# A graph attention layer on one core: column terms in the bank additions, pair totals on GpSimd, a rebuilt setup, and the penalty of four tiles on VectorE

## The chip, the cores and the metric

The kernel runs on one core of one Trainium2 chip. The metric is the device time of one launch in microseconds; beside it stands one execution that was recorded by the hardware profiler. PE is TensorE, DVE is VectorE, ACT is ScalarE, POOL is GpSimd, SP is SyncE, which here only issues DMAs.

## What is computed

8192 nodes with 256 features; `adj` is a dense 8192 x 8192 matrix, most of whose entries are zero. There are H = 8 heads of D = 32 features each, and every entry of `adj` above zero is an edge.

```python
h = (x @ W.T).reshape(n, H, D)            # x: relu of the normalised input
s_src = einsum('nhd,hd->nh', h, a_src);  s_dst = einsum('nhd,hd->nh', h, a_dst)
attn = s_src[:, None, :] + s_dst[None, :, :]
attn = attn + adj_matrix[:, :, None] * We[:, 0] + be
attn = where(adj_matrix > 0, attn, -inf)
attn = softmax(leaky_relu(attn, 0.2), axis=1)
h_out = einsum('ijh,jhd->ihd', attn, h).reshape(n, H * D)
return h_out + x @ Wr.T + br              # and the input is added outside
```

## The kernel before, in words

**Setup.** The whole of `x` (64 tiles of 128 rows) is loaded into SBUF. VectorE takes the statistics of all 64 tiles (`bn_stats`, L683), then a loop handles one tile at a time: ScalarE normalises it (L495), TensorE turns it (L968) and projects it (L976, L979, L982), ScalarE copies the projection out of PSUM (L501), and VectorE makes a table row for every node (L697 to L716), in which each head's features are already multiplied by an exponential of the node's column term. SP stores the tables in HBM. After the loop the row terms are read back, split into three bf16 parts (L739 to L747), stored and read again.

**Main loop.** The output is made in 16 blocks of 512 target nodes (i), and each block goes over 64 tiles of 128 source nodes (j). One tile of one block is a round, so there are 1024 rounds. In a round:

- GpSimd makes the penalty of the tile (L431: -2^100 where `adj` is not above zero) and adds it to `adj` in place (L433). `adj` arrives four tiles at a time.
- TensorE turns the tile into one of four PSUM banks V (L1003, four 128 x 128 transposes), and ScalarE keeps a scaled copy and the scaled magnitude in SBUF (L537, L538).
- For each of the 8 heads TensorE adds the head's row term to the bank (L1016, from `drow`, the three bf16 parts), and VectorE makes the score from the bank (L785, one instruction of 128 x 512 a head). The next head's row term goes into the same bank once VectorE has read it. A round does heads 0 to 2 of its own tile, 3 to 5 of the tile before and 6 and 7 of the one before that, in slots 0 to 7, so that three banks take turns.
- ScalarE takes the exponential of one head of two tiles at once (L544, 128 x 1024).
- TensorE multiplies the exponentials with the head's features (L1024, into the banks NUM) and with the table's two columns for the totals (L1029, into DEN). Numerators and totals of two heads stand in four different groups of 32 columns of the array and run side by side. An fp32 matmul shows as two instructions in the trace.

At the end of a block the sums are copied out, turned and divided, and the residual is added. Each engine's order is written out by hand: `one_round` and `two_rounds` on TensorE say between which row additions a piece of the sums stands. All waits are semaphores: TensorE's row addition waits for `e_ready` (a score was made), VectorE's score for `v_ready` (a row was added), ScalarE's exponential for `e_ready`, and TensorE's sums for `p_ready` (an exponential was taken). This is how a row is added before:

```python
for n, (at, h, half) in enumerate(tiles):
    rows = slice(n * D, n * D + D)
    mm(V[at % 4][:, :], sel[rows, h, :], drow[rows, half, :], ...).then_inc(v_ready, 2 // len(tiles))
```

Two rows of two tiles use 32 different rows of the array each, and run side by side.

Of the kernel before, what the change touches and what calls it, by code (L numbers as in the profile page):

```python
# [4 lines left out]
F32 = mybir.dt.float32  # L5
# [7 lines left out]
P = 128  # L13
# [4 lines left out]
EPS = 1e-5  # L18
# [9 lines left out]
HW = D + 3  # L28
HX = H * HW + 2 * H
# [3 lines left out]
T_TOP, T_DEEP = 20.0, 80.0  # L33
LIMIT = 512.0
G = P // D
NS = 3 * H
FREE0 = 16
PREP0 = 8


def gat_layer(nc, x, adj, W, We, be, a_src, a_dst, Wr, br, out):
    ctx = ExitStack()
    with ctx:
# [7 lines left out]
        plain_dram = nc.dram_tensor("plain_dram", [N, C], F32).ap()  # L51
        resid_dram = nc.dram_tensor("resid_dram", [N, C], F32).ap()
        ssrc_dram = nc.dram_tensor("ssrc_dram", [H, N], F32).ap()
        split_dram = nc.dram_tensor("split_dram", [3, H, N], BF16).ap()

        work = sb("work", [P, 8192])
        ps = sb("ps", [P, H, 4, IB])
        pen = sb("pen", [P, 2, NI, P])
        drow = sb("drow", [P, 2, IB], BF16)
        sel = sb("sel", [P, H, P], BF16)  # L60
# [12 lines left out]
        unit_col = sb("unit_col", [P, 3])  # L73
        eye = sb("eye", [P, P])
        zeros = sb("zeros", [P, 512], BF16)
        plain = sb("plain", [P, C])
# [5 lines left out]
        w_inv = sb("w_inv", [P, H])  # L82
        w_cut = sb("w_cut", [P, H])
        w_fac = sb("w_fac", [P, H])
# [3 lines left out]
        tmax = sb("tmax", [P, H])  # L88
        tmin = sb("tmin", [P, H])
        smin = sb("smin", [P, H])  # L90
        smax = sb("smax", [P, H])
        ends = sb("ends", [P, 4 * H])
        ends_all = sb("ends_all", [P, 4 * H])
        slope_t = sb("slope_t", [P, H])
        high_p = sb("high_p", [P, H])
        high_n = sb("high_n", [P, H])
        reach = sb("reach", [P, H])
        reach_top = sb("reach_top", [P, 1])
        mag_top = sb("mag_top", [P, 1])
        shift = sb("shift", [P, H])  # L100

        raw = work[:, 0:4096].rearrange("p (s n j) -> p s n j", s=2, n=NI)
        tbl = work[:, 4096:8192].rearrange("p (t a i) -> p t a i", t=4, a=2)
# [7 lines left out]
        used = [0]  # L111

        def part(n):
            used[0] += n
            assert used[0] <= 8192
            return work[:, used[0] - n:used[0]]

        wsb = part(2 * CK * C).rearrange("p (m o k) -> p m o k", m=2, o=CK)
        amat = part(CK * 2 * H).rearrange("p (o m) -> p o m", o=CK)
        acol = part(CK * 2).rearrange("p (o m) -> p o m", o=CK)  # L120
        wall = part(CK * (2 * C + 2 * H)).rearrange("p (k n) -> p k n", k=CK)
# [3 lines left out]
        w_col = part(1)  # L125
        w_col_abs = part(1)
        w_col_mag = part(1)
        w_col_sgn = part(1)
        w_col_inv = part(1)
# [4 lines left out]
        xn = part(2 * C).rearrange("p (s c) -> p s c", s=2)  # L134
        xb = part(2 * C).rearrange("p (s c) -> p s c", s=2)
        hnT = part(2 * CK * P).rearrange("p (s k i) -> p s k i", s=2, k=CK)
        tt = part(2 * H).rearrange("p (s h) -> p s h", s=2)
        tf = part(2 * H).rearrange("p (s h) -> p s h", s=2)
        et = part(2 * H).rearrange("p (s h) -> p s h", s=2)
        tab = part(2 * HX).rearrange("p (s n) -> p s n", s=2)  # L140
        hp = part(2 * (C + 2 * H)).rearrange("p (s c) -> p s c", s=2)
        rs = part(2 * C).rearrange("p (s c) -> p s c", s=2)
        ssT = part(2 * P).rearrange("p (s c) -> p s c", s=2)
        split_in = ps[:, 0, 0, :]
        split_mid = ps[:, 0, 1, :]
        split_low = ps[:, 0, 2, :]
        split_bf = sb("split_bf", [P, 3, 512], BF16)
# [6 lines left out]
        flip, projA, projB = banks[0:2], banks[2:4], banks[4:6]  # L154

# [4 lines left out]
        tab_zero = sem("tab_zero")  # L160
        sel_step = sem("sel_step")
# [8 lines left out]
        aggr_done = sem("aggr_done")  # L170
        rstd_done = sem("rstd_done")
# [3 lines left out]
        xn_free = sem("xn_free")  # L175
# [3 lines left out]
        proj_read = sem("proj_read")  # L179
        t_ready = sem("t_ready")  # L180
        tf_ready = sem("tf_ready")
        et_ready = sem("et_ready")
        tab_ready = sem("tab_ready")
        hp_ready = sem("hp_ready")
        hp_stored = sem("hp_stored")
        stored = sem("stored")
        smax_step = sem("smax_step")
# [4 lines left out]
        split_here = sem("split_here")  # L192
        split_step = sem("split_step")
        split_ready = sem("split_ready")
        split_stored = sem("split_stored")
# [4 lines left out]
        drow_zero = sem("drow_zero")  # L200
        pen_ready = sem("pen_ready")
        mask_step = sem("mask_step")
# [6 lines left out]
        p_free = sem("p_free")  # L209
# [16 lines left out]
        exact_plain = sem("exact_plain")  # L226
# [34 lines left out]
        def _(sp):  # L261
# [7 lines left out]
            sp.dma_start(w_col[0:H, :], We).then_inc(small_here, 16)  # L269
# [7 lines left out]
            with sp.Fori(0, T // 2) as it:  # L277
                for k in range(2):
                    t = it * 2 + k
                    sp.wait_ge(tab_ready, t + 1)  # L280
                    sp.dma_start(table_dram[bass.ds(t * P, P), :], tab[:, k, :]).then_inc(stored, 16)
                    sp.wait_ge(hp_ready, t + 1)
                    sp.dma_start(plain_dram[bass.ds(t * P, P), :], hp[:, k, 0:C]).then_inc(hp_stored, 16)
                    sp.dma_start(resid_dram[bass.ds(t * P, P), :], rs[:, k, :]).then_inc(stored, 16)
                    sp.dma_start(ssrc_dram[:, bass.ds(t * P, P)], ssT[0:H, k, :]).then_inc(stored, 16)
# [992 lines left out]
```

## Time and profile before

| what | value |
|---|---|
| median of 3 runs | 6450.35 us (6448.74 to 6451.58) |
| the profiled execution, its time | 6448.97 us |
| the profiled execution, its span | 6447.2 us |
| PE, DVE, ACT, POOL busy (share of the span) | 96%, 88%, 86%, 53% |
| mean granted TensorE clock | 0.993 of full speed |
| first and last score (L785) start at | 344.3 and 6424.6 us |

The span runs from the first to the last instruction. Matmuls are pipelined and their ends are modelled, so that a busy PE is not yet a PE at its peak; the spacing of its starts says more than its busy time.

### The profile page before, as it was taken

The page shows a single profiled execution, that of the slowest core. Times are in us where ns is not written, and L with a number is a line of the kernel's source. Part 1 is how long each engine was busy: PE and PEld are TensorE (multiplying, and loading weights), DVE is VectorE, ACT ScalarE, POOL GpSimd, SP SyncE. Part 2 cuts the span into 40 slices and gives each one's busy share as a digit, 9 for nine tenths or more (in the row PEclk, how much of TensorE's full clock was granted, in tenths as well). Part 3 has the DMA queues.
Part 4 walks back from the last instruction along what each step waited for, and adds up shares of the span by engine and source line. Part 5 has one row for each costly group of instructions (what it writes and reads, how often), then busy time and mean ns, then how long its engine had stood idle before and what let it go on. Part 6 is the DMA issues. An engine that isn't in the chain of part 4 may idle for free. (4 is left out here: it accounts for less than half of the span.)

```text
span 6447.2 us, 140766 instructions
## 1 busy us (share of the span) xinstructions
PE 6212.9 (96%) x46167; PEld 1570.1 (24%) x46167; DVE 5680.1 (88%) x9239; ACT 5528.9 (86%) x6490; POOL 3401.4 (53%) x2221
## 2 busy tenths in 40 slices
PE   5689999999999999999999999999999999999999
PEld 3422222222222222222222222222222222222222
DVE  4479998998999899898999989999899989999998
ACT  3479898898989889898998989899898988989897
POOL 2155555555555555555555555555555555555553
PEclk9989999999999999999999999999999999999999
DMA  3222222222222222222222222222222222222222
GB/s 124 96 84 72 70 72 77 73 79 63 72 79 72 72 69 79 72 70 71 72 79 71 79 65 72 79 71 79 65 79 71 72 71 72 79 71 72 73 70 61
DMA packets 332356, 481.10 MB, mean 75 GB/s; under 512 B 17896, under 2 KB 200472, under 8 KB 332184
## 3 DMA queue, kind: packets, MB, share of 16 engines
q1 hardware_dynamic: 332184, 478.80, 25.5%
q8 instruction: 108, 1.77, 0.1%
q14 instruction: 64, 0.52, 0.0%
HBM read 443.21 MB, written 35.52 MB: 74 GB/s over the span
## 5 line engine op out<-in xcount | busy, mean ns | idle before, releaser
L785 DVE SCALAR_TENSOR_TENSOR ps<-bank,table,work 128x512 f32<-128x512 f32 x8192 | 5505.3, 743 | 568.0 <-PE bank L1016 561.7
L544 ACT ACTIVATE ps<-ps,shift 128x1024 f32<-128x1024 f32 x4096 | 4427.2, 1145 | 395.5 <-DVE ps L785 394.2
L1024 PE MATMUL bank<-ps,table 128*32 128x512 f32 x16384 | 4342.1, 606 | 5.7 <-ACT ps L544 5.6
L1029 PE MATMUL bank<-ps,table 128*2 128x512 f32 x16384 | 4240.4, 593 | 0.0
L431 POOL TENSOR_SCALAR pen<-work 128x512 f32<-128x512 f32 x1025 | 1969.6, 1922 | 2643.4 <-DMA work<-in_adj_dram 2563.5
L1016 PE MATMUL bank<-drow,sel 32*128 32x512 bf16 x8192 | 1597.3, 386 | 62.0 <-DVE ps L785 39.0
L433 POOL TENSOR_TENSOR work<-work,pen 128x512 f32<-128x512 f32 x1025 | 1313.5, 1281 | 85.4
L1016 PEld LDWEIGHTS bank<-drow,sel 32*128 32x128 bf16 x8192 | 386.5, 91 | 3492.2 <-DVE ps L785 3421.1
L537 ACT ACTIVATE work<-bank 128x512 f32<-128x512 f32 x1025 | 604.4, 590 | 318.6 <-PE bank L1003 318.6
L1024 PEld LDWEIGHTS bank<-ps,table 128*32 128x32 f32 x16384 | 601.3, 108 | 871.7 <-issue 746.9
L1003 PE MATMUL bank<-eye,work 128*128 128x128 f32 x4100 | 676.5, 288 | 23.7 <-POOL work L433 18.4
L538 ACT ACTIVATE work<-bank 128x512 f32<-128x512 f32 x1025 | 606.1, 591 | 0.0
L1003 PEld LDWEIGHTS bank<-eye,work 128*128 128x128 f32 x4100 | 431.6, 141 | 259.5 <-issue 237.2
L1029 PEld LDWEIGHTS bank<-ps,table 128*2 128x2 f32 x16384 | 391.9, 82 | 41.4 <-issue 41.4
L407 POOL TENSOR_TENSOR work<-ps,work 128x256 f32<-128x256 f32 x64 | 46.5, 727 | 240.2 <-DVEq L719 234.2
L976 PE MATMUL bank<-work 128*128 128x272 f32 x256 | 74.9, 415 | 58.9 <-ACT work L506 58.9
L706 DVE TENSOR_SCALAR work<-bank,work 8x128 f32<-8x128 f32 x64 | 21.8, 341 | 106.5 <-DMA ssrc_dram<-work 106.5
L506 ACT ACTIVATE work<-bank 128x256 f32<-128x256 f32 x64 | 24.6, 385 | 78.7 <-DVEq L719 78.3
L968 PE MATMUL bank<-eye,work 128*128 128x128 f32 x128 | 28.2, 305 | 50.4 <-ACT work L495 50.4
L979 PE MATMUL bank<-work 128*128 128x256 f32 x256 | 66.6, 383 | 0.0
L697 DVE TENSOR_TENSOR work<-work,be_all 128x8 f32<-128x8 f32 x64 | 14.3, 223 | 57.0 <-ACT work L501 56.9
L976 PEld LDWEIGHTS bank<-work 128*128 128x128 f32 x256 | 43.9, 191 | 77.3 <-DVEq L719 71.4
(117 smaller groups left out, 600.6 us busy)
## 6 DMA issues: line engine op xcount, KB each, us to landing
work<-in_adj_dram SPq DMA_DIRECT2D x257, 1024.0 KB, 5.3
table<-table_dram SPq DMA_DIRECT2D x512, 296.0 KB, 2.9
table_dram<-work SPq DMA_DIRECT2D x64, 148.0 KB
ps<-in_x_dram SPq DMA_DIRECT2D x8, 1024.0 KB, 11.9
plain_dram<-work SPq DMA_DIRECT2D x64, 128.0 KB, 1.7
resid_dram<-work SPq DMA_DIRECT2D x64, 128.0 KB
resid<-resid_dram SPq DMA_DIRECT2D x16, 512.0 KB, 5.1
out_dram<-result SPq DMA_DIRECT2D x16, 512.0 KB, 4.1
```

What stands on the lines that cost most here:

```text
L431: gp.tensor_scalar(pen[:, at % 2], tile, 0.0, -BIG, ALU.is_le, ALU.mult).then_inc(pen_ready, 1)
L433: gp.tensor_tensor(tile, tile, pen[:, at % 2], ALU.add).then_inc(masked, 1)
L537: nc.scalar.activation(tbl[:, at, 0, :], V[at][:, :], ACT.Copy, scale=-SLOPE / (1.0 - SLOPE))
L538: nc.scalar.activation(tbl[:, at, 1, :], V[at][:, :], ACT.Abs, scale=1.0 / (1.0 - SLOPE))\
L544: nc.scalar.activation(ps[:, h, 2 * two:2 * two + 2, :], ps[:, h, 2 * two:2 * two + 2, :], ACT.Exp, bias=shift[:, h:h + 1], scale=scales[h ...
L785: v.scalar_tensor_tensor(ps[:, h, at % 4, :], V[at % 4][:, :], table[:, at // 2, at % 2, H * HW + h:H * HW + h + 1], tbl[:, at % 4, bass.d ...
L976: mm(projA[k][:, 0:C + 2 * H], hnT[:, k, c, :], wall[:, c, 0:C + 2 * H], start=(c == 0), stop=(c == CK - 1))
L979: mm(projB[k][:, 0:C], hnT[:, k, c, :], wall[:, c, C + 2 * H:], start=(c == 0), stop=(c == CK - 1))
L1003: ins = mm(bank[:, c * P:(c + 1) * P], raw[:, at // 4, c, at % 4 * P:(at % 4 + 1) * P], eye[:, :], start=(c == 0), stop=False, is_transpos ...
L1016: mm(V[at % 4][:, :], sel[rows, h, :], drow[rows, half, :], start=False, stop=False, skip_group_check=True).then_inc(v_ready, 2 // len(tiles))
L1024: mm(NUM[h // G][g:g + D, :], table[:, u, j, h * HW:h * HW + D], ps[:, h, 2 * (u % 2) + j, :], start=(j == 0 and h in fresh), stop=False, ...
L1029: ins = mm(DEN[g:g + 2, :], table[:, u, j, c:c + 2], ps[:, h, 2 * (u % 2) + j, :], start=(j == 0 and h in fresh and h < G), stop=False, sk ...
```

## The change

**Column terms.** `drow` gets rows of ones and `sel` three rows of column terms for each tile (bf16 parts, loaded by SP with the tile's table), so that the addition that brings the row term brings the column term too. The table holds plain features, and the totals no longer need a column of the table. A row addition uses all 128 rows of the array now and is cut into four matmuls of 32 columns, one in each column group, where it was one matmul of 128 columns on 32 rows.

**Pair totals.** For the heads in places 4 to 7, GpSimd adds the exponentials of the two tiles of a pair (`add_pairs`, 128 x 2048), and TensorE takes their totals once a pair instead of once a tile. `PLACE` reorders the heads in `ps` so that four numerators, or four totals, run side by side.

**Penalty.** GpSimd's L431 is gone. VectorE makes the penalty of four tiles in one instruction (128 x 2048), after slot 4 in every fourth round; GpSimd's `mask` adds it for four tiles at once.

**Setup.** The 64 tiles are written out instead of a loop, with four buffers where there were two, statistics by groups of 8 tiles, stores by quarters of 16 tiles, and the shift is worked out after the first two rounds.

The pieces of the diff stand in this order: SP's load of a pair of tiles, GpSimd's mask and pair addition, VectorE's penalty and its place among the scores, TensorE's row addition and its order in a round, and VectorE's part of the setup.

```diff
+            def load_pair(pair, u, s):
+
+                sp.wait_ge(rest_summed, u * 2 + (REST0 - 4))
+                sp.dma_start(table[:, s], table_dram[bass.ds(pair * 2 * P, 2 * P), :]
                              .rearrange("(n p) c -> p n c", p=P)).then_inc(table_here[s], 16)
+                sp.dma_start(sel[NS:KR, s], col_dram[:, bass.ds(pair * 2, 2)]).then_inc(table_here[s], 16)
...
-                tile = raw[:, at // 4, :, at % 4 * P:(at % 4 + 1) * P]
-                gp.tensor_scalar(pen[:, at % 2], tile, 0.0, -BIG, ALU.is_le, ALU.mult).then_inc(pen_ready, 1)
-                gp.wait_ge(pen_ready, t + 1)
-                gp.tensor_tensor(tile, tile, pen[:, at % 2], ALU.add).then_inc(masked, 1)
...
+            def mask(t, s):
+                gp.wait_ge(pen_ready, t + 4)
+                gp.tensor_tensor(raw[:, s], raw[:, s], pen[:, :, :], ALU.add).then_inc(masked, 4)
...
+            def add_pairs(r, s, first=False):
+
+                v = (s + 1) % 2
+                lo, hi = (5, 7) if first else (4, 8)
+                gp.wait_ge(p_ready, r * 4 + 8)
+                gp.wait_ge(pairs_summed, r + (PAIR0 - 2))
+                gp.tensor_tensor(dsum[:, s % 2, lo - 4:hi - 4, :], ps[:, lo:hi, 2 * v, :], ps[:, lo:hi, 2 * v + 1, :],
+                                 ALU.add).then_inc(paired, 2)
+
+            def eight(r, first=False, final=False):
+
+                for n in range(2):
+                    add_pairs(r + 4 * n, 2 * n, first and n == 0)
+                    add_pairs(r + 4 * n + 2, 2 * n + 1)
+                    if not (final and n == 1):
+                        mask(r + 4 * n + 8, n)
...
+            def penalise(t, s):
+
+                dve.wait_ge(adj_here[s], t * 2 + (16 - 8 * s))
+                dve.wait_ge(masked, t)
+                v.tensor_scalar(pen[:, :, :], raw[:, s], 0.0, -BIG, ALU.is_le, ALU.mult).then_inc(pen_ready, 4)
...
+                    score(r, 4, 4, (i - 1) % 8, r * 8 + 5)
                 else:
                     no_score(r, 4)
+                if i % 4 == 0 and new and (two_old or i):
+                    penalise(r + 4, 1 - i // 4)
                 if two_old:
+                    score(r, 5, 7, (i - 2) % 8, r * 8 + 6)
...
+            def add_row(at, h, half):
+
+                for g in range(G):
+                    cols = slice(g * D, (g + 1) * D)
+                    ins = mm(V[at % 4][cols, :], sel[:, at // 2, at % 2, h, cols], drow[:, half, :],
+                             start=False, stop=False, skip_group_check=True)
+                ins.then_inc(v_ready, 1)
+
+            def next_row(r, k, at, h, half):
+
+                pe.wait_ge(e_ready, r * 8 + (k + 1))
+                add_row(at % 8, h, half)
...
                 pe.wait_ge(kept, r + 1)
...
+                add_row(i, 0, half)
                 if not begin:
+                    pe.wait_ge(e_ready, r * 8 - 2)
                 prepare(r + 1, (i + 1) % 8)
...
+                    next_row(r - 1, 6, i - 1, 3, of_one)
...
                 late()
...
+                    next_row(r - 1, 7, i - 2, 6, of_two)
...
                 b()
+                next_row(r, 0, i, 1, half)
...
+                    next_row(r, 1, i - 1, 4, of_one)
...
                 c()
...
+                    next_row(r, 2, i - 2, 7, of_two)
...
+                next_row(r, 3, i, 2, half)
                 d()
...
+                    next_row(r, 4, i - 1, 5, of_one)
...
+            def rest(t):
+                dve.wait_ge(proj_done, t + 1)
+                v.tensor_copy(logits[:, :, t, :], projB[t % 2][:, 0:2 * H].rearrange("p (m h) -> p m h", m=2))
+                dve.wait_ge(xb_ready, t + 1)
+                if t >= 4:
+                    dve.wait_ge(rs_stored[t % 4], 16 * (t // 4))
+                v.tensor_tensor(rs[:, t % 4, :], projB[t % 2][:, 2 * H:C + 2 * H], xb[:, t % 4, :], ALU.add).then_inc(rs_ready, 1)
```

On TensorE this is the beginning of a round of the first block before (`bank<-drow,sel` is a double row addition, `bank<-eye,work` the turning, `bank<-ps,table` a group of two numerators and two totals):

```order
L1016 MATMUL bank<-drow,sel 128x512 x2
L1003 MATMUL bank<-eye,work 128x128 x4
L1024 MATMUL bank<-ps,table 32x512 x2
L1029 MATMUL bank<-ps,table 2x512 x2
L1016 MATMUL bank<-drow,sel 128x512 x2
L1024 MATMUL bank<-ps,table 32x512 x2
L1029 MATMUL bank<-ps,table 2x512 x2
L1016 MATMUL bank<-drow,sel 128x512 x2
```

Behind these stand one more group of sums, the next double row addition and a last group of sums. A round so has four double row additions, four groups of four sums and one turning.

After the change an even round begins like this on TensorE (`bank<-ps,unit_col` is a group of four totals of one tile):

```order
L1132 MATMUL bank<-drow,sel 32x512 x4
L1290 ISA
L1119 MATMUL bank<-eye,raw 128x128 x4
L1138 ISA
L1132 MATMUL bank<-drow,sel 32x512 x4
L1144 MATMUL bank<-ps,table 32x512 x4
L1138 REGISTER_ALU
L1132 MATMUL bank<-drow,sel 32x512 x4
L1149 MATMUL bank<-ps,unit_col 8x512 x4
```

Rows are added one at a time, in four pieces, each with a wait of its own: 16 groups of row additions in a pair of rounds, seven groups of sums (four in the even round, three in the odd one) and two turnings.

On VectorE the penalty stands behind the fifth score of every fourth round:

```order
L873 SCALAR_TENSOR_TENSOR ps<-bank,table,work 128x512
L872 REGISTER_ALU
L873 SCALAR_TENSOR_TENSOR ps<-bank,table,work 128x512
L902 ISA
L904 TENSOR_SCALAR pen<-raw 128x2048
L872 REGISTER_ALU
L873 SCALAR_TENSOR_TENSOR ps<-bank,table,work 128x512
```

Before, only L785 and its register instructions stood there. On GpSimd the loop of eight rounds holds now:

```order
L481 TENSOR_TENSOR work<-ps 128x2048
L436 REGISTER_ALU
L437 TENSOR_TENSOR raw<-raw,pen 128x2048
L479 ISA
L480 REGISTER_ALU
L481 TENSOR_TENSOR work<-ps 128x2048
```

L481 is `add_pairs`, L437 is `mask`: two pair additions, one mask, where there were eight times L431 and L433.

## Rows read from the trace of the kernel before

**Rows 1.** The page: span and busy engines, two groups of instructions.
```profile
span 6447.2 us, 140766 instructions
PE 6212.9 (96%) x46167; PEld 1570.1 (24%) x46167; DVE 5680.1 (88%) x9239; ACT 5528.9 (86%) x6490; POOL 3401.4 (53%) x2221
...
L431 POOL TENSOR_SCALAR pen<-work 128x512 f32<-128x512 f32 x1025 | 1969.6, 1922 | 2643.4 <-DMA work<-in_adj_dram 2563.5
```

**Rows 2.** Line L785: duration least, median, most (ns); first and last start (us).
```profile
L785 DVE SCALAR_TENSOR_TENSOR ps<-bank,table,work x8192: 652/743/754, 344.3 to 6424.6; 128x512 f32<-128x512 f32 x200
```

**Rows 3.** Timeline of DVE, two rounds: start, us, instruction, idle before.
```profile
2103.80 5.36 DVE L785 SCALAR_TENSOR_TENSOR ps<-bank,table,work 128x512 f32<-128x512 f32 x8 [0.44 <-PE bank L1016]
2109.60 2.73 DVE L785 SCALAR_TENSOR_TENSOR ps<-bank,table,work 128x512 f32<-128x512 f32 x4 [0.44 <-PE bank L1016]
```

**Rows 4.** Timeline of PE in one of these rounds.
```profile
2101.45 0.39 PE L1016 MATMUL bank<-drow,sel 32*128 32x512 bf16 x2
2101.77 0.66 PE L1003 MATMUL bank<-eye,work 128*128 128x128 f32 x4
2102.35 0.62 PE L1024 MATMUL bank<-ps,table 128*32 128x512 f32 x2
...
2102.81 0.60 PE L1024 MATMUL bank<-ps,table 128*32 128x512 f32 x2
2103.34 0.39 PE L1016 MATMUL bank<-drow,sel 32*128 32x512 bf16 x2
...
2104.64 0.39 PE L1016 MATMUL bank<-drow,sel 32*128 32x512 bf16 x2
```

**Rows 5.** Timeline of ACT in the same stretch.
```profile
2102.46 0.60 ACT L537 ACTIVATE work<-bank 128x512 f32<-128x512 f32 x1 [0.55 <-PE bank L1003]
...
2103.43 6.34 ACT L544 ACTIVATE ps<-ps,shift 128x1024 f32<-128x1024 f32 x6
2109.67 0.58 ACT L537 ACTIVATE work<-bank 128x512 f32<-128x512 f32 x1
```

**Rows 6.** Groups by shape, 2000 to 5000 us: a GpSimd addition of 1024 elements.
```profile
L423 POOL TENSOR_TENSOR result<-result,resid 128x1024 f32<-128x1024 f32 x8 | 19.1, 2387 | 0.0
```

**Rows 7.** Groups by shape, 322 to 345 us: DVE on SBUF operands alone.
```profile
L741 DVE TENSOR_TENSOR ps<-ps,split_bf 128x512 f32<-128x512 f32 x1 | 0.7, 691 | 0.0
L739 DVE CAST split_bf<-ps 128x512 bf16<-128x512 f32 x1 | 0.4, 427 | 5.3 <-DMA ps<-ssrc_dram 5.3
```

**Rows 8.** Timeline of the setup, 200 to 206 us.
```profile
201.03 0.73 POOL L407 TENSOR_TENSOR work<-ps,work 128x256 f32<-128x256 f32 x1 [3.54 <-DVEq L719]
...
201.42 1.16 PE L976 MATMUL bank<-work 128*128 128x272 f32 x4 [0.54 <-ACT work L506]
201.59 0.19 DVE L697 TENSOR_TENSOR work<-work,be_all 128x8 f32<-128x8 f32 x1 [0.80 <-ACT work L501]
...
202.41 1.03 PE L979 MATMUL bank<-work 128*128 128x256 f32 x4
...
203.91 0.44 PE L968 MATMUL bank<-eye,work 128*128 128x128 f32 x2
...
205.40 0.72 POOL L407 TENSOR_TENSOR work<-ps,work 128x256 f32<-128x256 f32 x1 [3.65 <-DVEq L719]
...
205.89 0.26 DVE L697 TENSOR_TENSOR work<-work,be_all 128x8 f32<-128x8 f32 x1 [0.80 <-ACT work L501]
```

**Rows 9.** Line L697 in the whole setup; columns as in Rows 2.
```profile
L697 DVE TENSOR_TENSOR work<-work,be_all x64: 168/192/267, 48.0 to 317.4; 128x8 f32<-128x8 f32 x64
```

**Rows 10.** Timeline of the setup's beginning: statistics, and the first projection.
```profile
11.92 7.99 DVE L683 BATCH_NORM_STATS2 work<-ps 128x6 f32<-128x256 f32 x24
...
42.86 2.15 PE L976 MATMUL bank<-work 128*128 128x272 f32 x4 [0.20 <-ACT work L506]
```

**Rows 11.** Timeline of PE: a row addition after idle time.
```profile
3759.98 0.39 PE L1016 MATMUL bank<-drow,sel 32*128 32x512 bf16 x2 [2.73 <-issue]
```

**Rows 12.** One window behind it: us, then PE, PEld, DVE, ACT, POOL busy, PEclk, DMA share, GB/s.
```profile
3760.00:3764.00 4.00, 4.00 (x20) 1.12 (x24) 0.80 (x2) 1.08 (x2) 3.83 (x3) 0.57 0.02 6
```

More of the change, by code:

```diff
@@ L557, in no_exp, with round_pair @@
                 act.sem_inc(p_ready, 1)
-            def round_pair(r, s, old=True, new=True, before=None):
-                this, prev = s % 2, (s - 1) % 2
+            def round_pair(r, s, old=True, new=True, before=None, first=False):
+                v = (s + 1) % 2
                 if new:
@@ L583, in round_pair @@
                 if new:
[L584 removed]
+                    exp(r, 11, 1, v)
                 else:
@@ L596, in block @@
                     round_pair(ib * T + 2 * s, s, old=not (first and s == 0),
-                               before=ib - 1 if s == 1 and not first else None)
+                               before=ib - 1 if s == 1 and not first else None, first=first and s == 0)
                 with act.Fori(1, OCTS) as o:
@@ new lines, in _ @@
+            variance(0)
+            norm(0)
+            variance(1)
+            for t in range(T):
+                rest(t)
+                if t % XT == 2 and t // XT + 1 < XL:
+                    norm(t // XT + 1)
+                if t % XT == 4 and t // XT + 2 < XL:
+                    variance(t // XT + 2)
+                for g in range(NQ):
+                    if t == g * QT + QT - 1:
+                        quarter(g)
+                    if g < NQ - 1 and t == g * QT + QT + 3:
+                        split(g)
@@ L824, in one_round @@
                 if one_old:
-                    score(r, 1, 3, (i - 1) % 8, r * 8 + 4, pair - 2 if not even else None)
+                    if not even:
+                        dve.wait_ge(first_summed, r + (FIRST0 - 1 - half_summed))
+                    score(r, 1, 3, (i - 1) % 8, r * 8 + 2)
                 else:
@@ L834, in one_round @@
                 if new:
-                    score(r, 3, 1, i, r * 8 + 6, pair - 4 if even else None)
+                    score(r, 3, 1, i, r * 8 + 4)
                 else:
@@ L846, in one_round @@
                 if new:
-                    score(r, 6, 2, i, r * 8 + 8, pair - 4 if even else None)
+                    score(r, 6, 2, i, r * 8 + 7)
                 else:
@@ L850, in one_round @@
                 if one_old:
-                    score(r, 7, 5, (i - 1) % 8, r * 8 + 10, pair if not even else None)
+                    score(r, 7, 5, (i - 1) % 8, r * 8 + 8)
                 else:
```

990 lines of the change are left out of this document (527 added, 463 removed).

## The prediction

> **What bounds the kernel now.** I read the page first: PE is busy for 96% of the span, VectorE for 88%, GpSimd for 53% [rows 1]. Busy shares don't say who waits for whom, so the next views are the timelines of a steady stretch. VectorE makes eight scores in a row and then waits 0.44 us for a row addition; from 2103.80 to 2109.60 that is a round of 5.80 us [rows 3]. Eight scores take 5.36 us, the last one 0.74 [rows 2, 3], so a score occupies VectorE for (5.36 - 0.74) / 7 = 0.66 us, and VectorE alone needs 8 x 0.66 = 5.28 us a round. PE has no gap: a double row addition and a group of sums come every 1.30 us, four times, and the turning takes 0.58 [rows 4]: 5.2 + 0.58 = 5.8. ScalarE needs two copies (0.97 together) and four exponentials of about 1.04 (6.34 for six) a round, 5.1 us [rows 5]. So PE sets the round, with VectorE 0.5 us and ScalarE 0.7 us behind it. Scores start from 344.3 to 6424.6 us [rows 2]; 1024 x 5.80 = 5939 of these 6080 us are steady rounds, 141 are lost at the sixteen block bounds and at the start; 23 follow. The setup is 344 us.
>
> **The sum and its own time.** Span = setup + 1024 rounds + 141 + 23. The span is 6447.2 [rows 1]; the profiled execution took 6449.0, 1.4 below the median of the runs, which is nothing here. I keep 141 and 23, since the block bounds keep their form: an own term for the new order there would be a guess.
>
> **Setup.** Before, the first projection starts at 42.9, though the statistics of the first 24 tiles are done at 19.9 [rows 10]; then a tile comes every 4.4 us (205.40 - 201.03) because with two buffers each engine waits for the next in a ring [rows 8]. After, the first tile needs the statistics of 8 tiles alone: about 21. PE's own work on a tile is the distance of its starts: 0.99 for one projection (201.42 to 202.41), about as much for the other, 0.44 for the turning [rows 8]: 2.4 us. Four buffers should let PE run at 2.4 to 3.5; I take 2.7, since VectorE's and ScalarE's pieces are shorter than that. 21 + 64 x 2.7 + 6 for the last quarter = 200 (bounds 180 and 250): 144 us gained.
>
> **PE in the main loop.** A row addition is 512 bf16 columns. Before, it takes 0.32 to the next kind of work [rows 4]; a group of sums is two passes of 512 fp32 columns, 0.46 from the first pass to the second, and 0.53 from the second pass to the next row addition [rows 4]. So about 0.1 us goes where the cut of the array changes. The Trainium skill has the same in "TensorEngine Tiling (Array Packing)", Key Properties: a change of tiling mode drains TensorE; by this the new row additions, cut in 32 columns like the sums, save it, and without it 18 changes a pair would add 1.8 us. I take 0.23 us for a row group (half of a pass; above, 0.32), 0.90 for a group of sums, 0.68 for a turning with its change. A pair of rounds: 16 x 0.23 + 7 x 0.90 + 2 x 0.68 = 11.3 us, before 11.6. PE gains next to nothing: one group of sums in eight is saved and eight row slots are added.
>
> **The new chain between PE and VectorE.** Every row is now added singly, and each waits for a score: from a row addition to its score 0.46 us (2103.34 to 2103.80) [rows 3, 4], from a score's start to the next row in its bank 0.74 [rows 2] + 0.06 for the handover = 0.80. Where the sums stand thick (six groups from the start of a pair to slot 3 of its second round) PE is late and VectorE waits: 11 x 0.23 + 2 x 0.68 + 6 x 0.90 = 9.3 to that row, then 0.46 + 0.80 + 0.23 + 0.90 + 0.23 = 2.6 over VectorE and back to the next pair: 11.9 us a pair where nothing else is in the way, and 10.6 if the waits vanish and VectorE alone counts.
>
> **The penalty on VectorE.** No such instruction was run before; the nearest rows are two on SBUF operands, 512 elements each: two inputs 691 ns, a cast with one input 427 ns [rows 7]. The difference, 264 ns, is half of 512 elements at one a cycle, so one-input work goes two elements at a time: 163 ns + 2048 x 0.515 = 1.22 us; at one at a time 2.27. It occupies VectorE 0.08 less (as 0.66 to 0.74): 1.14 or 2.19 us, every fourth round.
>
> **What it meets.** In the setup the small addition L697 lasts 168 ns at least, 192 in the median, 267 at most [rows 9]. The timeline shows why: it starts at 201.59 and 205.89, while GpSimd adds (201.03 to 201.76, 205.40 to 206.12), and ends at 201.78 and 206.15 [rows 8], 0.02 to 0.03 us behind GpSimd both times, whichever its start. So GpSimd's instruction held it up to its end. The penalty takes elements two at a time, and I expect it held in the same way. The Trainium skill says in "SBUF — State Buffer", Who interferes with whom, that VectorE in a two-port mode and GpSimd exclude each other for a whole instruction, and that one-input work outside that mode does not collide; the held additions agree, and for one input no run here shows it. By this rule the wait is the one below, and 0 if the penalty went one at a time.
>
> How long: a GpSimd addition takes 0.73 us for 256 elements [rows 8] and 2.39 for 1024 [rows 6], so 2.39 + 1024 x 0.00216 = 4.6 for 2048. The pair addition starts when the last exponential of the pair before is done. It follows the second turning of that pair, at 9 x 0.23 + 0.68 + 4 x 0.90 = 6.35, done at 7.1; the copies take 0.97, six exponentials 6.34 [rows 5]: 14.4, or 2.5 us into the next pair of 11.9. GpSimd is busy from 2.6 to 7.2. VectorE comes to the penalty at 3.17 (row 3) + 0.46 + 2 x 0.66 = 4.95. It waits 2.25 us, with bounds 0 and 4.6. Behind it stand scores 5 to 7, the second turning (it waits for score 5), hence the copies and exponentials.
>
> Four rounds: by VectorE alone 32 x 0.66 + 1.14 + 2.25 = 24.5 us. By the chain: 11.9 for the pair without a penalty, and for the other 7.2 + 1.14 + 0.80 = 9.1 to the turning, 0.58 + 2 x (0.23 + 0.90) to slot 3's row, 2.6: 14.6; sum 26.5. Before: 23.2. I take 24.8, near VectorE's own sum: while VectorE is held PE is free and draws level, and in the kernel before an order written out in the same way costs PE no gap [rows 4]; the chain has every handover at its worst. 256 x 24.8 + 200 + 141 + 23 = 6713, by the two ends 6636 and 7148. The forecast is 6710 us, slower by 4%.
>
> What costs nothing: GpSimd has 4.6 for the mask and 2 x 4.6 for pairs in 25 us (before 1.92 + 1.28 a round [rows 1]), so it stays free. ScalarE keeps its work, 20.5 of 25. The column terms' DMAs are 3 rows a pair on a queue with one table load a pair. The copies at block ends have one group of totals more, inside 141.
>
> **Rivals.**
> - *The penalty is not held* (this ends on the other side). VectorE alone: 21.1 + 1.14 = 22.2; the chain: 11.9 + 12.35 = 24.25. Time 6047 to 6572, faster below 23.7 us for four rounds, that is, if the penalty waits under 1.5 us by VectorE's account. For it: no one-input instruction is seen held before, and if the exponentials come earlier or later than reckoned the penalty misses the addition. I put its likeliest time near 6200, for the same reason as above: 22.7 for four rounds. Chance 0.38.
> - *One element at a time, not held*: 23.3 to 25.3, 6329 to 6841, likeliest near 6430. Against it: the casts. 0.10.
> - *Held, and TensorE's clock falls.* While VectorE is held PE runs dry for some 2 us. After 2.73 us without work [rows 11] the granted clock was 0.57 in the next 4 us [rows 12], near the half level of 1.2 GHz, which loses 0.43 x 4 = 1.7 us. At every fourth round that is 435 us: 7150. Against it: PE's gap here is shorter than 2.73. 0.08.
> - The forecast, held at full clock: 0.44, by itself 6640 to 7150.
>
> **The numbers.** 0.2%, 13 us, is about what can be told from no change. Faster: most of the first rival (0.33) and half of the second (0.05), 0.38; same 0.05, the parts of both around 6450; slower 0.57. The range is 6150 to 7150: it leaves out half of the fall of the clock, 0.04, and the part of the first rival next to VectorE's own sum, 0.12.
>
> **What would show it.** First score near 200 us; L904 of 1.2 us if free, 3 to 4 if held, ending with GpSimd's L481 plus 1.1; row groups 0.23 apart from the sums behind them; rounds in the pair without a penalty at 5.6 to 6.0. It is wrong if L904 is near 1.2 us throughout, or if GpSimd is the one that is held; then the loop goes at 5.6 to 5.9 a round and the setup decides.

## The result, and the profile after

The changed kernel takes 7386.0 us in the median of 4 runs (7381.7 to 7389.4), the kernel before 6451.0 beside it; the ratio is 1.145, 95% interval 1.143 to 1.147. The forecast was 6710 us with a range of 6150 to 7150: the sign is right, the size is not, and the time lies above the range. The profiled execution has a span of 7387.6 us, 940 more than before [rows 1].

The page after, with the span, the busy engines and two groups (busy time and mean ns of one, then idle time before them and what ended it):

```profile
span 7387.6 us, 183067 instructions
...
PE 6333.0 (86%) x66463; PEld 2249.9 (30%) x66463; DVE 6547.6 (89%) x8936; ACT 5541.9 (75%) x6404; POOL 3632.6 (49%) x928
...
L1119 PE MATMUL bank<-eye,raw 128*128 128x128 f32 x4100 | 739.8, 308 | 728.1 <-DVE ps L873 728.1
...
L904 DVE TENSOR_SCALAR pen<-raw 128x2048 f32<-128x2048 f32 x255 | 902.8, 3540 | 0.0
```

PE fell from 96% to 86% [rows 1]. It now stands idle for 728 us ahead of the turning L1119, waiting for a score: 728 / 256 = 2.84 us a penalty in the mean, where it had no gap in a steady round before [rows 4]. The penalty L904 occupies VectorE for 3.54 us in the mean. The two lines by themselves (least, median, most in ns; first and last start in us):

```profile
L904 DVE TENSOR_SCALAR pen<-raw x255: 1214/3737/3753, 213.3 to 7332.6; 128x2048 f32<-128x2048 f32 x128
...
L873 DVE SCALAR_TENSOR_TENSOR ps<-bank,table,work x8192: 654/741/754, 183.3 to 7364.8; 128x512 f32<-128x512 f32 x200
```

The shortest penalty lasts 1.21 us, the usual one 3.74. The first score starts at 183.3 instead of 344.3 [rows 2], so the setup gained 161 us, and the scores themselves are as long as before. The loop lost the rest. VectorE's timeline over four rounds shows where (start, duration, instruction, idle time before it):

```profile
3997.26 3.73 DVE L904 TENSOR_SCALAR pen<-raw 128x2048 f32<-128x2048 f32 x1
4000.92 3.37 DVE L873 SCALAR_TENSOR_TENSOR ps<-bank,table,work 128x512 f32<-128x512 f32 x5
4004.66 0.75 DVE L873 SCALAR_TENSOR_TENSOR ps<-bank,table,work 128x512 f32<-128x512 f32 x1 [0.37 <-PE bank L1132]
4006.66 5.36 DVE L873 SCALAR_TENSOR_TENSOR ps<-bank,table,work 128x512 f32<-128x512 f32 x8 [1.25 <-PE bank L1132]
4012.27 5.54 DVE L873 SCALAR_TENSOR_TENSOR ps<-bank,table,work 128x512 f32<-128x512 f32 x8 [0.26 <-PE bank L1132]
4018.13 5.36 DVE L873 SCALAR_TENSOR_TENSOR ps<-bank,table,work 128x512 f32<-128x512 f32 x8 [0.32 <-PE bank L1132]
4023.74 1.41 DVE L873 SCALAR_TENSOR_TENSOR ps<-bank,table,work 128x512 f32<-128x512 f32 x2 [0.25 <-PE bank L1132]
4025.07 3.74 DVE L904 TENSOR_SCALAR pen<-raw 128x2048 f32<-128x2048 f32 x1
```

From one penalty to the next it is 27.81 us here, 27.73 in the median, where four rounds took 4 x 5.80 = 23.2 before [rows 3]. Two rounds of the four go at their own pace (4006.66 to 4012.27 to 4018.13, 11.47 us). The loss lies in the other two: in the penalty's 3.7 us, and in VectorE's waits of 0.37 and 1.25 us for PE behind it. GpSimd at the second penalty:

```profile
4023.17 4.57 POOL L481 TENSOR_TENSOR work<-ps 128x2048 f32<-128x2048 f32 x1 [7.39 <-ACT ps L597]
```

The pair addition runs from 4023.17 to 4027.74. The penalty starts in it, at 4025.07, and ends at 4028.81, 1.07 us behind it. PE meanwhile:

```profile
4024.59 0.60 PE L1132 MATMUL bank<-drow,sel 128*32 128x512 bf16 x8
4025.02 1.03 PE L1144 MATMUL bank<-ps,table 128*32 128x512 f32 x8
4025.88 0.60 PE L1132 MATMUL bank<-drow,sel 128*32 128x512 bf16 x8
4029.53 0.66 PE L1119 MATMUL bank<-eye,raw 128*128 128x128 f32 x4 [3.04 <-DVE ps L873]
...
4030.58 1.93 PE L1144 MATMUL bank<-ps,table 128*32 128x512 f32 x8
```

It has nothing to do from about 4026.3 on (two row groups of 0.215 us, started at 4025.88) until score 5 lets the turning go at 4029.53. Behind that gap the same group of sums lasts 1.93 us instead of 1.03. Two windows of the same stretch (us, then PE, PEld, DVE, ACT and POOL busy, PEclk, DMA share, GB/s):

```profile
4026.30:4029.50 3.20, 0.19 (x4) 0.00 (x0) 3.20 (x3) 0.04 (x1) 1.97 (x2) 1.00 0.00 0
4029.50:4033.00 3.50, 3.47 (x24) 1.25 (x28) 2.63 (x5) 2.78 (x4) 3.50 (x1) 0.61 0.00 0
```

The granted clock was full until the end of the gap, and 0.61 in the 3.5 us behind it (the half level of 1.2 GHz for most of them). Its mean over the whole execution is 0.931, before 0.993.

### The profile page after: what moved, and what is told of

Same layout as the page of the kernel before. It is cut to its first block and busy times, and to the rows that moved or that the text cites. A ratio compares the mean times of both kernels' runs of the same rounds, so it can differ in the third digit from the quotient of the medians.

```text
span 7387.6 us, 183067 instructions
## 1 busy us (share of the span) xinstructions
PE 6333.0 (86%) x66463; PEld 2249.9 (30%) x66463; DVE 6547.6 (89%) x8936; ACT 5541.9 (75%) x6404; POOL 3632.6 (49%) x928
## 5 line engine op out<-in xcount | busy, mean ns | idle before, releaser
L481 POOL TENSOR_TENSOR work<-ps 128x2048 f32<-128x2048 f32 (+1 forms) x512 | 2343.0, 4576 | 3285.4 <-ACT ps L597 3277.6
L1132 PE MATMUL bank<-drow,sel 128*32 128x512 bf16 x32768 | 2811.1, 396 | 259.2 <-DVE ps L873 223.4
L1144 PE MATMUL bank<-ps,table 128*32 128x512 f32 x16384 | 2360.7, 644 | 21.3 <-ACT sums L604 20.8
L1132 PEld LDWEIGHTS bank<-drow,sel 128*32 128x32 bf16 x32768 | 897.1, 99 | 2972.5 <-DVE ps L873 1668.1
L1119 PE MATMUL bank<-eye,raw 128*128 128x128 f32 x4100 | 739.8, 308 | 728.1 <-DVE ps L873 728.1
L437 POOL TENSOR_TENSOR raw<-raw,pen 128x2048 f32<-128x2048 f32 x257 | 1170.9, 4556 | 340.0 <-DVE pen L904 340.0
L1149 PE MATMUL bank<-ps,unit_col 128*8 128x512 f32 x8320 | 1149.2, 596 | 0.2 <-PEq L1279 0.2
L904 DVE TENSOR_SCALAR pen<-raw 128x2048 f32<-128x2048 f32 x255 | 902.8, 3540 | 0.0
L1119 PEld LDWEIGHTS bank<-eye,raw 128*128 128x128 f32 x4100 | 471.2, 151 | 1163.9 <-DVE ps L873 1011.8
L1149 PE MATMUL bank<-work,unit_col 128*8 128x512 f32 x4032 | 616.0, 684 | 0.3 <-PEq L1279 0.3
## 6 DMA issues: line engine op xcount, KB each, us to landing
ps<-in_x_dram SPq DMA_DIRECT2D x8, 1024.0 KB, 11.9
```

Of the source, the lines that this page charges most:

```text
L437: gp.tensor_tensor(raw[:, s], raw[:, s], pen[:, :, :], ALU.add).then_inc(masked, 4)
L481: gp.tensor_tensor(dsum[:, s % 2, lo - 4:hi - 4, :], ps[:, lo:hi, 2 * v, :], ps[:, lo:hi, 2 * v + 1, :], ALU.add).then_inc(paired, 2)
L904: v.tensor_scalar(pen[:, :, :], raw[:, s], 0.0, -BIG, ALU.is_le, ALU.mult).then_inc(pen_ready, 4)
L1119: ins = mm(bank[:, c * P:(c + 1) * P], raw[:, at // 4, c, at % 4 * P:(at % 4 + 1) * P], eye[:, :], start=(c == 0), stop=False, is_transpos ...
L1132: ins = mm(V[at % 4][cols, :], sel[:, at // 2, at % 2, h, cols], drow[:, half, :], start=False, stop=False, skip_group_check=True)
L1144: return mm(NUM[m // G][g:g + D, :], table[:, at, j, h * D:(h + 1) * D], ps[:, m, 2 * v + j, :], start=fresh, stop=False, skip_group_check ...
```

## The experiments

Eight kernels were run, each made from the changed one by a single change. "Four rounds" is the median distance from one penalty to the next. A time without a range is that of a single run; runs of one kernel lie within 0.2% of each other here.

**The penalty at the start of its round.** Nothing is taken away; L904 stands five scores earlier.

```diff
+                if i % 4 == 0 and new and (two_old or i):
+                    penalise(r + 4, 1 - i // 4)
                 if new:
                     if even:
                         dve.wait_ge(first_summed, r + (FIRST0 - 2))
...
-                if i % 4 == 0 and new and (two_old or i):
-                    penalise(r + 4, 1 - i // 4)
                 if two_old:
```

> VectorE's penalty stands ahead of slot 0 of every fourth round instead of behind slot 4; nothing else is changed. In the trace of the changed kernel GpSimd's pair addition starts about 1.7 us after that slot, so a penalty of 1.2 us is over by then. Theory 'held, and TensorE runs dry': the penalty shrinks from 3.7 to 1.2 us, the granted clock stays at 1.00, four rounds go from 28.05 to 28.05 - 2.6 - 1.7 = 23.7 us, the time to about 6280 us. Rival 'the single row additions bind TensorE and VectorE': the wait only moves, four rounds stay above 27 us, over 7100 us. Rival 'the penalty is long by itself': it stays at 3.7 us and the time stays within 1% of 7386.

Measured: 6355.0 us (6353.9 to 6357.6), ratio to before 0.985 [0.984, 0.987]. Four rounds take 23.49 us (23.7 expected), the mean clock is 0.992. VectorE and GpSimd around one penalty:

```profile
4020.06 3.38 DVE L873 SCALAR_TENSOR_TENSOR ps<-bank,table,work 128x512 f32<-128x512 f32 x5 [0.32 <-PE bank L1132]
4023.36 1.22 DVE L904 TENSOR_SCALAR pen<-raw 128x2048 f32<-128x2048 f32 x1
4024.49 7.33 DVE L873 SCALAR_TENSOR_TENSOR ps<-bank,table,work 128x512 f32<-128x512 f32 x11
```

```profile
4025.09 4.59 POOL L481 TENSOR_TENSOR work<-ps 128x2048 f32<-128x2048 f32 x1 [6.88 <-ACT ps L597]
```

GpSimd is idle from 4018.2 to 4025.1; the penalty falls into that and lasts 1.22 us. Six of the 255 are still held (4.79 us at most). The place alone turned 14.5% slower into 1.5% faster. The time is 75 us above the expected 6280, which took 2.6 us off every penalty: the mean falls from 3.54 to 1.30 us, by 2.24. The new place takes away the hold and the fall of the clock at once; the next runs separate them.

**No penalty at all.** It is left out of the loop: `pen` is set to zero once, and VectorE only raises the semaphore.

```diff
-                v.tensor_scalar(pen[:, :, :], raw[:, s], 0.0, -BIG, ALU.is_le, ALU.mult).then_inc(pen_ready, 4)
+                dve.sem_inc(pen_ready, 4)
...
+            dve.wait_ge(masked, 8)
+            v.memset(pen[:, :, :], 0.0)
```

> VectorE's penalty is left out of the loop (only its waits and its signal stay, and the penalty that GpSimd adds is zero, so entries that are not edges count as edges). Theory 'held, and TensorE runs dry': 3.7 us of VectorE and 1.7 us of clock are gone in every four rounds, which leaves 28.05 - 3.7 - 1.7 = 22.7 us and some 6000 to 6050 us; the rounds without a penalty stay as they are, near 5.7. Rival 'the single row additions bind': over 6900 us.

Measured: 6217.0 us, about 170 above the expectation. VectorE over two rounds:

```profile
4003.71 5.36 DVE L873 SCALAR_TENSOR_TENSOR ps<-bank,table,work 128x512 f32<-128x512 f32 x8 [0.33 <-PE bank L1134]
4009.32 5.54 DVE L873 SCALAR_TENSOR_TENSOR ps<-bank,table,work 128x512 f32<-128x512 f32 x8 [0.25 <-PE bank L1134]
4015.18 5.36 DVE L873 SCALAR_TENSOR_TENSOR ps<-bank,table,work 128x512 f32<-128x512 f32 x8 [0.32 <-PE bank L1134]
```

A pair takes 4015.18 - 4003.71 = 11.47 us, so four rounds 22.94, and VectorE waits for a row addition in both rounds. So the pace without any penalty is that of the chain between PE and VectorE and not VectorE's own 10.6: the expectation missed in the same direction as the forecast. The penalty where it is not held costs (6355 - 6217) / 256 = 0.54 us of its 1.14: eleven scores run behind it without a wait (4024.49 above), where VectorE waits for PE at every eighth without it.

**The row addition in one piece** of 128 columns instead of four of 32.

```diff
-                for g in range(G):
-                    cols = slice(g * D, (g + 1) * D)
-                    ins = mm(V[at % 4][cols, :], sel[:, at // 2, at % 2, h, cols], drow[:, half, :], ...)
-                ins.then_inc(v_ready, 1)
+                mm(V[at % 4][:, :], sel[:, at // 2, at % 2, h, :], drow[:, half, :], ...).then_inc(v_ready, 1)
```

> A row addition is one matmul of 128 columns instead of four of 32. Theory 'cutting the array otherwise costs 0.1 us each time': between a row addition and sums on either side about 14 changes a pair come back, and TensorE's dense stretch of six groups of sums grows by 12 x 0.1 us in each pair: four rounds go from 28.05 to 30 to 31 us, 7900 to 8100 us, and in the timeline a row group lies 0.32 ahead of the sums and not 0.215. Rival 'the four pieces cost issue time': the same or faster than 7386.

Measured: 7288.7 us, four rounds 27.33, a miss: it is faster than the changed kernel, not slower. PE, VectorE and GpSimd:

```profile
4002.07 0.66 PE L1119 MATMUL bank<-eye,raw 128*128 128x128 f32 x4 [1.78 <-DVE ps L873]
...
4009.09 1.07 PE L1141 MATMUL bank<-ps,table 128*32 128x512 f32 x8
4010.09 0.39 PE L1130 MATMUL bank<-drow,sel 128*128 128x512 bf16 x1
4010.41 1.04 PE L1146 MATMUL bank<-ps,unit_col 128*8 128x512 f32 x8
```

```profile
4005.78 5.49 DVE L873 SCALAR_TENSOR_TENSOR ps<-bank,table,work 128x512 f32<-128x512 f32 x8 [0.47 <-PE bank L1130]
...
4018.34 5.49 DVE L873 SCALAR_TENSOR_TENSOR ps<-bank,table,work 128x512 f32<-128x512 f32 x8 [0.55 <-PE bank L1130]
...
4025.70 2.97 DVE L904 TENSOR_SCALAR pen<-raw 128x2048 f32<-128x2048 f32 x1
```

```profile
4023.03 4.56 POOL L481 TENSOR_TENSOR work<-ps 128x2048 f32<-128x2048 f32 x1 [8.17 <-ACT ps L597]
```

The cost of the changed cut is there: 1.00 us from the sums to the row (4010.09 - 4009.09) and 0.32 from the row to the next sums, where the changed kernel has 0.86 (4025.02 to 4025.88) and 0.215 (two rows from 4024.59 to 4025.02). So the rival, which gave the right sign, is right for another reason than its own. A pair without a penalty takes 4018.34 - 4005.78 = 12.56 us on VectorE instead of 11.47. What the expectation left out is that the pair addition moves against the penalty: it starts 2.67 us ahead of the penalty instead of 1.90, so L904 lasts 2.97 instead of 3.74, PE's gap is 1.78 instead of 3.04, and the granted clock stays at 1.00 (mean 0.994). A window over such a gap and the 3.5 us behind it:

```profile
4000.00:4005.60 5.60, 3.81 (x26) 1.02 (x25) 5.31 (x7) 2.83 (x4) 4.37 (x2) 1.00 0.05 5
```

The pair with the penalty so takes 27.33 - 12.56 = 14.77 us instead of 27.73 - 11.47 = 16.26, which is more than the other pair loses. How the 1.49 us divide between the hold and the clock was not run.

**The gap filled.** Ten matmuls of zeros into a bank that is used at block ends alone stand ahead of the turning that waits.

```diff
                 add_row(i, 0, half)
+                for _ in range(fill):
+                    mm(turn_bank[:, :], zeros[:, 0:P], zeros[:, :], start=True, stop=True, skip_group_check=True)
                 if not begin:
                     pe.wait_ge(e_ready, r * 8 - 2)
...
+                                   fill=10 if s % 2 == 0 else 0)
```

> TensorE gets ten matmuls of zeros (0.21 us each, into the bank that is used at block ends alone) ahead of the turning that waits for the penalty; the penalty stays where it was. Theory 'the clock falls because TensorE runs dry': the penalty stays at 3.7 us, but the granted clock goes from 0.93 to 1.00, and 1.0 to 1.7 us of every four rounds come back: 6950 to 7130 us. Rival 'the fall of the clock is hidden, since VectorE binds': the clock rises, the time stays within 1% of 7386.

Measured: 7005.1 us, mean clock 0.990. PE at one penalty, and the window behind it:

```profile
4064.77 2.11 PE L1290 MATMUL bank<-zeros 128*128 128x512 bf16 x9 [0.16 <-issue]
4067.65 0.66 PE L1119 MATMUL bank<-eye,raw 128*128 128x128 f32 x4 [0.78 <-DVE ps L873]
...
4068.54 1.03 PE L1144 MATMUL bank<-ps,table 128*32 128x512 f32 x8
```

```profile
4068.00:4071.50 3.50, 3.34 (x39) 0.96 (x37) 3.48 (x6) 3.15 (x5) 3.50 (x1) 1.00 0.15 33
```

The penalty still lasts 3.74 us and the turning still starts 0.79 us behind the score's start, but the sums behind it take 1.03 and the clock is 1.00. Four rounds: 26.14 us. PE does more work and the kernel is 381 us faster, so about that much was the clock (by four rounds 256 x 1.59 = 407).

**The penalty three scores later**, behind slot 7 of the same round (the same two lines, moved to the end of `one_round`).

> The penalty stands three scores later, behind slot 7 of the same round. Theory (VectorE is held up to the end of GpSimd's pair addition, whenever it starts): the wait of 2.66 us shrinks by three scores, 1.98, to 0.68; the median of L904 is 1.76 us, it still ends 1.08 us after the pair addition, PE's turning no longer stands behind it, so no gap of PE above 2 us and the granted clock stays near 0.99. Four rounds: 23.49 + 0.68 = 24.2, time near 6535 us (6480 to 6650). Rival 1 (each fourth round realigns, so the addition starts just ahead of the penalty wherever it stands): L904 3.7 again, time 6900 to 7100 us. Rival 2 (the long instruction is slow by itself in this place, not because of GpSimd's): 3.7 too.

Measured: 6485.7 us, four rounds 24.07, clock 0.992. VectorE and GpSimd:

```profile
4013.43 1.78 DVE L904 TENSOR_SCALAR pen<-raw 128x2048 f32<-128x2048 f32 x1
```

```profile
4009.52 4.60 POOL L481 TENSOR_TENSOR work<-ps 128x2048 f32<-128x2048 f32 x1 [7.30 <-ACT ps L597]
```

The addition ends at 4014.12, the penalty at 4015.21: 1.09 behind it. The penalty waits 4014.12 - 4013.43 = 0.69 us for the addition's end instead of 2.67, less by just the three scores. The rivals (it realigns, or it is slow by itself) gave 3.7.

**The penalty two scores earlier**, ahead of slot 3.

> The penalty stands two scores earlier, ahead of slot 3 of the same round. Theory (held to the end of the pair addition): the addition starts 1.91 us ahead of the penalty in the changed kernel, and 1.91 - 1.32 = 0.59 ahead of it here; the wait grows to 3.99 us, L904 to 5.07, PE runs dry for longer and its clock falls: 27.74 + 1.33 = 29.1 us for four rounds, near 7730 us (7500 to 7900). An earlier penalty would then be worse, though one at the start of the round is better. Rival (what counts is that the penalty blocks slot 5 and the turning; an earlier place gives PE more cover): faster than the changed kernel, 6900 to 7300 us, L904 3.7 or less. If the pair addition moves behind the penalty: L904 1.2 and 6350 to 6450 us.

Measured: 7886.6 us, four rounds 29.84, clock 0.905. VectorE, GpSimd and PE:

```profile
4016.99 5.37 DVE L904 TENSOR_SCALAR pen<-raw 128x2048 f32<-128x2048 f32 x1
```

```profile
4016.74 4.53 POOL L481 TENSOR_TENSOR work<-ps 128x2048 f32<-128x2048 f32 x1 [7.42 <-ACT ps L597]
```

```profile
4023.08 0.62 PE L1132 MATMUL bank<-drow,sel 128*32 128x512 bf16 x4 [4.51 <-DVE ps L873]
```

The addition starts 0.25 us ahead of the penalty, a little less than the 0.59 expected, and ends at 4021.27; the penalty ends at 4022.36, 1.09 behind it. Earlier is worse here, and the start of the round is best: what decides is where the addition lies, not how early the penalty comes.

**The pair addition in four pieces**; the penalty stays where the change put it.

```diff
-                gp.tensor_tensor(dsum[:, s % 2, lo - 4:hi - 4, :], ps[:, lo:hi, 2 * v, :], ps[:, lo:hi, 2 * v + 1, :],
-                                 ALU.add).then_inc(paired, 2)
+                for m in range(lo, hi):
+                    ins = gp.tensor_tensor(dsum[:, s % 2, m - 4, :], ps[:, m, 2 * v, :], ps[:, m, 2 * v + 1, :],
+                                           ALU.add)
+                ins.then_inc(paired, 2)
```

> The penalty stays where the change put it; GpSimd's pair addition of 128x2048 is issued as four additions of 128x512, one head pair each, nothing else changed. By the rows of before (0.73 us for 256 elements, 2.39 for 1024) a piece takes 1.28 us. Theory (one GpSimd instruction holds VectorE's two-at-a-time instruction up, to that instruction's end and no further): the penalty comes 1.91 us after the first piece starts, in the second piece, and waits 0.65 us; L904 about 1.7 us in the median, never above 2.5; PE does not run dry, clock near 0.99, four rounds 23.49 + 0.65 = 24.1, near 6520 us (6420 to 6650). Rival (GpSimd's next instruction follows at once and VectorE gets no turn between them): the four pieces take 5.1 us, L904 4.2 to 4.3 us, 7450 to 7600 us.

Measured: 6484.2 us, four rounds 24.03, clock 0.993; the penalty lasts 1.64 us in the median and 1.66 at most. VectorE and GpSimd (L482 is the piece):

```profile
4011.13 1.63 DVE L906 TENSOR_SCALAR pen<-raw 128x2048 f32<-128x2048 f32 x1
```

```profile
4009.15 5.97 POOL L482 TENSOR_TENSOR work<-ps 128x512 f32<-128x512 f32 x4 [6.51 <-ACT ps L599]
...
4021.64 5.04 POOL L482 TENSOR_TENSOR work<-ps 128x512 f32<-128x512 f32 x4 [1.95 <-ACT ps L599]
```

Only GpSimd's instruction was cut, and the penalty fell from 3.74 to 1.64 us. VectorE gets its turn between two pieces although GpSimd's next one is ready, and then GpSimd waits: four pieces take 5.97 us with a penalty among them and 5.04 without.

**The penalty in halves**, one ahead of slot 3 of the round before, where VectorE waits 0.32 us for PE, the other ahead of slot 0.

```diff
+                n = slice(part * 2, part * 2 + 2)
+                v.tensor_scalar(pen[:, n, :], raw[:, s, n, :], 0.0, -BIG, ALU.is_le, ALU.mult).then_inc(pen_ready, 2)
...
+                if i % 4 == 0 and new and (two_old or i):
+                    penalise(r + 4, 1 - i // 4, 1)
...
+                if i % 4 == 3 and not last:
+                    penalise(r + 5, i // 4, 0)
```

> The penalty is made in two instructions of 128x1024: the first ahead of slot 3 of every fourth round's last, where VectorE waits 0.32 us for PE in the run with the penalty first and GpSimd is idle from 4018.20 to 4025.09, the second ahead of slot 0 of the round after, where GpSimd is idle too. Theory (the penalty costs only what VectorE's own waits don't cover): each half lasts 0.16 + 1024 x 0.000515 = 0.69 us and is not held; the first covers a wait of 0.32, so four rounds take about 23.2 instead of 23.49, and the time is near 6280 us (6260 to 6330). Rival (the chain between PE and VectorE has no room where VectorE waits, since the wait is PE's lateness from the round before and comes back in the next): four rounds of 23.5 to 23.8, 6355 to 6430 us. If a half is held by GpSimd it shows as a median of L904 above 1 us.

Measured: 6267.5 us (6265.8 to 6267.8), ratio to before 0.971 [0.970, 0.973], four rounds 23.14, clock 0.994. It is the fastest of the kernels here that make the penalty. VectorE and GpSimd:

```profile
4060.32 0.68 DVE L906 TENSOR_SCALAR pen<-raw 128x1024 f32<-128x1024 f32 x1
4060.91 3.38 DVE L873 SCALAR_TENSOR_TENSOR ps<-bank,table,work 128x512 f32<-128x512 f32 x5
4064.21 0.68 DVE L906 TENSOR_SCALAR pen<-raw 128x1024 f32<-128x1024 f32 x1
```

```profile
4065.67 4.60 POOL L481 TENSOR_TENSOR work<-ps 128x2048 f32<-128x2048 f32 x1 [6.78 <-ACT ps L597]
```

Both halves lie in the 6.78 us in which GpSimd waits, and the first one takes the place of the wait of 0.32 us, which is gone. The rival (the wait comes back in the next round) gave 6355 or more.

## Why the prediction was wrong

The time of four rounds comes apart like this, each part the difference of two measured kernels:

| part | us in four rounds | from |
|---|---|---|
| PE's clock falls | 27.73 - 26.14 = 1.59 | changed kernel, gap filled |
| VectorE is held by the pair addition | 26.14 - 23.49 = 2.65 | gap filled, penalty at the start |
| the penalty itself, as far as no wait covers it | 23.49 - 22.94 = 0.55 | penalty at the start, no penalty |
| the rest of the change in the loop (column terms, single rows, pair totals) | 22.94 - 23.20 = -0.26 | no penalty, before |

The sum is 4.53, by construction 27.73 - 23.20, and times 256 it is 1160 us. The second part has a witness of its own: the penalty itself lasts 3.74 - 1.22 = 2.52 us longer when it is held. The setup gives back 161. Block bounds cost 83 us (7364.8 - 183.3 - 256 x 27.73) where 141 were kept; 1160 - 161 - 58 = 941, and the span grew by 940.4. Part of that 58 is shown: the mean penalty is 0.20 us shorter than the median one, 255 x 0.20 = 50 us, since some are not held (the shortest lasts 1.21) or held for less; the rest is not followed further.

**Setup: right in sum, its terms off both ways.** The first score starts at 183.3 against 200 (bounds 180 and 250). The first projection of a tile in the setup (least, median, most in ns; first and last start in us), and a stretch of PE, VectorE and GpSimd:

```profile
L1087 PE MATMUL bank<-work x256: 379/379/796, 19.2 to 167.8; 128*128 128x256 f32 x128
```

```profile
71.87 1.03 PE L1087 MATMUL bank<-work 128*128 128x256 f32 x4
...
73.87 1.03 PE L1087 MATMUL bank<-work 128*128 128x256 f32 x4
...
81.19 2.04 PE L1087 MATMUL bank<-work 128*128 128x256 f32 x4 [5.15 <-DVE result L761]
```

```profile
76.07 4.94 DVE L745 TENSOR_SCALAR work<-work 128x8 f32<-128x8 f32 x1
```

```profile
73.84 7.14 POOL L433 TENSOR_SCALAR pen<-raw 128x2048 f32<-128x2048 f32 x1
```

The first projection starts at 19.2 (21 said). A tile comes every 2.00 us where PE does not wait and every 148.6 / 64 = 2.3 in the mean (2.7 taken; before, 4.4 [rows 8]), and 15.5 us follow from the last one to the first score (6 taken). One of PE's waits is the hold again: L745, 0.17 us elsewhere, lasts 4.94 and ends at 81.01, 0.03 behind GpSimd's penalty of four tiles (L433, which the setup still has); L761 stands behind it, and PE, which waits for that, is idle for 5.15 us.

**PE's work: right.** Row groups stand 0.215 us apart (4024.59 to 4025.02 for two; 0.23 said), a group of sums takes 0.86 (0.90), and the cut no longer changes between them. With the row in one piece it changes again, and 0.10 and 0.14 us a change are back. The Trainium skill's "TensorEngine Tiling (Array Packing)", Key Properties, says that TensorE drains there, and the run agrees. A pair without a penalty takes 11.47 us; the chain gave 11.9.

**The hold: right in its kind, 0.3 us short.** Free, the penalty lasts 1.22 us as worked out from the cast [rows 7]. The pair addition lasts 4.57 (4.6 said). The penalty comes 1.90 us behind the addition's start instead of 4.95 - 2.6 = 2.35, so it waits 2.67 us and not 2.25, and takes 3.66 us of VectorE up to the next score where 1.14 + 2.25 = 3.39 were reckoned. The prediction had the hold from a small addition with two inputs and said that nothing showed it for one input; the step from the one to the other was an inference, and it came out. That the addition holds it, and up to its end, stands on the moved penalties: whatever its start, it ends 1.07 to 1.09 us behind the addition, with holds of 0.7, 2.7 and 4.3 us, and it falls to 1.64 us in all when only the addition is cut. The Trainium skill says in "SBUF — State Buffer", Who interferes with whom, that of VectorE in a two-port mode and GpSimd the first to issue has the shared ports for its whole instruction and the other blocks; all the kernels with a penalty agree, and so does the held piece of GpSimd's addition. The rival "not held" names the right condition, and its likeliest time near 6200 is near what the kernel does where the penalty misses the addition (6267 and 6355); its 22.7 us for four rounds are short (23.14 and 23.49 measured), by the same step as below.

**The step that failed** is "I take 24.8, near VectorE's own sum: while VectorE is held PE is free and draws level". The chain end of the same paragraph, 26.5, was the right one: at full clock the four rounds take 26.14, and the pair with the penalty 26.14 - 11.47 = 14.67, where the chain gave 14.6. VectorE's own sum with the measured hold is 32 x 0.66 + 3.66 = 24.8, so that even at full clock VectorE waits 1.3 us for PE in four rounds. PE cannot draw level, for the reason that the prediction itself names one paragraph earlier: its next instruction, the turning, waits for score 5, which stands behind the penalty. PE is 1.2 us ahead when the penalty starts (4026.3 - 4025.07) and then has nothing. The expectation for the kernel without a penalty repeated the error on a smaller scale.

**The second failed step** is the price and the chance of the fallen clock, 0.08 with "PE's gap here is shorter than 2.73". The gap is the penalty with its hold, 3.66 us to the next score, plus 0.80 from that score to the turning, less the 1.2 that PE has in hand: 3.2 us (3.04 by the profile's own count). It was put at "some 2", about the hold of 2.25 alone, without the penalty's own 1.1. The fall of 1.7 us was sized well (1.59 measured), but it was added to 24.8; added to the chain's 26.5 it gives 28.2, and with the other terms 256 x 28.2 + 364 = 7583, 2.7% above the result.

Every sign that the prediction named for itself came out: the first score at 183 us, L904 at 3.74, its end 1.07 behind L481's, row groups 0.215 apart, 5.74 a round in the pair without a penalty. They are signs of the hold and of the pace elsewhere; none of them watches PE behind the hold, where the 24.8 failed.

**What the change is worth without the hold.** With the halves placed where GpSimd is idle, four rounds take 23.14 against 23.20 before. The span falls by 6447.2 - 6265.3 = 181.9 us, of which 344.3 - 184.7 = 159.6 are setup. In the loop the change's parts and the penalty on VectorE cancel; nearly all the gain is the setup's.

## What to carry to other kernels

Before a long one-input instruction on SBUF operands goes to VectorE, look up on GpSimd's timeline what runs at that moment: here five scores earlier made 1031 us of 7386, and in halves 1118. When an engine is held, ask which instruction of the next engine stands behind the held one; if it is the very next, nothing draws level and the chain's sum counts, not the busiest engine's. An idle stretch of PE that a stall opens can have a second price in the granted clock (here 1.59 us behind 3.04, none seen behind 1.78), and filling it with useless work shows how much.

## What the hardware showed that was not expected

- The granted clock was 0.61 in the 3.5 us behind 3.04 us without work, and the sums there took 1.93 instead of 1.03 us; before, it fell likewise behind 2.73 [rows 11, 12]. It stayed at 1.00 behind 1.78 us without work, at the same place once in four rounds.
- A change in PE's own work moved GpSimd's addition against the penalty: a kernel whose ordinary pairs are 1.09 us slower was 97 us faster in all.
- A waiting VectorE instruction goes ahead of GpSimd's next one though that is ready at once (the pair addition in four pieces); the price on GpSimd is 0.93 us, and the penalty lasts 1.64 us instead of 3.74.
